# Splitting the folded weights ahead of the routed value columns, with one pair of filler matmuls in place of two

### Which function is being tuned?

```python
q = x @ Wq.T + bq
k = x @ Wk.T + bk
v = x @ Wv.T + bv
a = q @ k.T * scale + spatial_encoding + edge_encoding
return jax.nn.softmax(a, axis=-1) @ v
...
for e in range(E):
    h = jax.nn.relu(xf @ w1[e] + b1[e]) @ w2[e] + b2[e]
    y = _layernorm(xf + h, gamma[e], beta[e])
    w = jnp.sum(jnp.where(idx == e, gates, 0.0), axis=-1)
    out = out + w[:, None] * y
...
x = x + _L0_gnn_ref(_layernorm(x, axis=-1), adj, adj, Wq, bq, Wk, bk, Wv, bv)
x = x + _L0_ffn_ref(_layernorm(x, axis=-1)[None], router_w, w1, b1, w2, b2, gamma, beta)[0]
```

### Which lines change?

ScalarE splits the folded q-k weights and the shift column (`take_fold`) as soon as the folds and the router's column sums are there, ahead of the copies of key tiles 1 and 2; the centred router and the routed values come in a `take_route` of their own, behind those copies. VectorE centres the router ahead of the moments of tiles 3 and 4, takes the low parts in the same new order, and has three other steps exchanged: the shift of tiles 3 and 4 between key tiles 1 and 2, and key tile 3 ahead of the shift of tiles 5 to 7. ScalarE's copies of the biases come behind the normalising of tile 3. TensorE has one filler in place of two, and its first value matmul waits on `route_ready` in place of `fold_ready`. The load of `b1_rows` waits for the biases. The three new semaphores' declarations are left out here.

```diff
@@ -362,7 +365,7 @@
                     .then_inc(w2_loaded, 16)
             sp.dma_start(norm_sb[:].rearrange("p e a d -> p (e a d)"), norm_rows.rearrange("(o e) a d -> o (e a d)", o=1)
                          .broadcast_to((P, E * 3 * D))).then_inc(norm_loaded, 16)
-            sp.wait_ge(fold_ready, 1)
+            sp.wait_ge(bias_ready, 1)
             sp.dma_start(b1_rows[:], b1).then_inc(b1_loaded, 16)
 
             def store_tile(t, rows):
@@ -446,8 +449,9 @@
                         pe.matmul(psum[:, 4, a:a + 1], wqk_sb[:, 1, o, at], wqk_sb[:, 0, o, D:D + 1],
                                   start=(o == 0), stop=(o == DC - 1))
                 for o in range(DC):
-                    pe.matmul(psum[:, 4, DC:DC + 1], wqk_sb[:, 0, o, D:D + 1].broadcast_to((P, P)),
-                              wqk_sb[:, 1, o, D:D + 1], start=(o == 0), stop=(o == DC - 1))
+                    m = pe.matmul(psum[:, 4, DC:DC + 1], wqk_sb[:, 0, o, D:D + 1].broadcast_to((P, P)),
+                                  wqk_sb[:, 1, o, D:D + 1], start=(o == 0), stop=(o == DC - 1))
+                m.then_inc(biases_done, 1)
 
             def route_values():
 
@@ -494,8 +498,8 @@
             turn_xn(1)
             turn_xn(2)
             route_values()
-            keep_busy(2)
-            pe.wait_ge(fold_ready, 1)
+            keep_busy(1)
+            pe.wait_ge(route_ready, 1)
             for t in range(T - 2):
                 values(t)
                 if t + 3 < T:
@@ -698,13 +702,17 @@
             def take_fold():
 
                 dve.wait_ge(fold_hi_ready, 1)
-                dve.tensor_tensor(wv_lo[:, :, AT_U:AT_U + E], psum[:, 4, 32:32 + DC * E].rearrange("p (c e) -> p c e", c=DC),
-                                  wv_hi[:, :, AT_U:AT_U + E].bitcast(F32), ALU.subtract)
-                dve.tensor_tensor(wv_lo[:, :, AT_W:AT_W + E], wrc[:], wv_hi[:, :, AT_W:AT_W + E].bitcast(F32), ALU.subtract)
                 dve.scalar_tensor_tensor(wv_lo[:, :, AT_SHIFT], psum[:, 5:5 + DC, D], QK_SCALE,
                                          wv_hi[:, :, AT_SHIFT].bitcast(F32), ALU.mult, ALU.subtract)
                 dve.scalar_tensor_tensor(qk_lo[:], psum[:, 5:5 + DC, 0:D], QK_SCALE,
                                          qk_hi[:].bitcast(F32), ALU.mult, ALU.subtract).then_inc(fold_ready, 1)
+
+            def take_route():
+
+                dve.wait_ge(route_hi_ready, 1)
+                dve.tensor_tensor(wv_lo[:, :, AT_W:AT_W + E], wrc[:], wv_hi[:, :, AT_W:AT_W + E].bitcast(F32), ALU.subtract)
+                dve.tensor_tensor(wv_lo[:, :, AT_U:AT_U + E], psum[:, 4, 32:32 + DC * E].rearrange("p (c e) -> p c e", c=DC),
+                                  wv_hi[:, :, AT_U:AT_U + E].bitcast(F32), ALU.subtract).then_inc(route_ready, 1)
 
             def take_v(t):
                 dve.wait_ge(v_hi_ready, t + 1)
@@ -732,18 +740,19 @@
             find_shift(1)
             take_xT(0)
             split_wv()
+            centre_router()
             dve.wait_ge(x34_loaded, 16)
             find_moments(2)
-            centre_router()
+            take_fold()
             take_xT(1)
+            find_shift(2)
             take_xT(2)
-            take_fold()
-            find_shift(2)
+            take_route()
             dve.wait_ge(x57_loaded, 16)
             find_moments(3)
             take_v(0)
+            take_xT(3)
             find_shift(3)
-            take_xT(3)
             take_v(1)
             take_xT(4)
             dve.wait_ge(x_loaded, 32)
@@ -1048,14 +1057,22 @@
 
             def take_fold():
 
+                act.wait_ge(colsum_done, 1)
+                act.activation(wv_hi[:, :, AT_SHIFT], psum[:, 5:5 + DC, D], ACT.Copy, scale=QK_SCALE)
+                act.activation(qk_hi[:], psum[:, 5:5 + DC, 0:D], ACT.Copy, scale=QK_SCALE).then_inc(fold_hi_ready, 1)
+
+            def take_route():
+
                 act.wait_ge(wrc_ready, 1)
                 act.activation(wv_hi[:, :, AT_W:AT_W + E], wrc[:], ACT.Copy)
                 act.wait_ge(fold_done, 1)
                 act.activation(wv_hi[:, :, AT_U:AT_U + E], psum[:, 4, 32:32 + DC * E].rearrange("p (c e) -> p c e", c=DC),
-                               ACT.Copy)
-                act.activation(wv_hi[:, :, AT_SHIFT], psum[:, 5:5 + DC, D], ACT.Copy, scale=QK_SCALE)
-                act.activation(qk_hi[:], psum[:, 5:5 + DC, 0:D], ACT.Copy, scale=QK_SCALE).then_inc(fold_hi_ready, 1)
-                act.wait_ge(fold_ready, 1)
+                               ACT.Copy).then_inc(route_hi_ready, 1)
+
+            def take_biases():
+
+                act.wait_ge(route_ready, 1)
+                act.wait_ge(biases_done, 1)
                 act.activation(bv_logit[:], psum[:, 4, 16:16 + E], ACT.Copy)
                 act.activation(q_bias[:], psum[:, 4, 0:DC], ACT.Copy, scale=QK_SCALE)
                 act.activation(bias_dot[:], psum[:, 4, DC:DC + 1], ACT.Copy, scale=QK_SCALE).then_inc(bias_ready, 1)
@@ -1077,10 +1094,12 @@
             split_wv()
             normalise(1)
             normalise(2)
+            take_fold()
             take_xnT(1)
             take_xnT(2)
-            take_fold()
+            take_route()
             normalise(3)
+            take_biases()
             for t in range(T - 2):
                 take_v(t)
                 if t + 4 < T:
```

More of the change, by code:

```diff
@@ L242, in block_kernel @@
         fold_done = sem("fold_done")
+        biases_done = sem("biases_done")
+        route_hi_ready = sem("route_hi_ready")
+        route_ready = sem("route_ready")
         fold_hi_ready = sem("fold_hi_ready")
```

### What did one profiled run look like?

One profiled execution on the slowest core, in us unless ns is written; L12 is line 12 of the kernel. 1 busy time (PEld: TensorE's weight loads), 2 busy tenths in 40 slices (PEclk: granted clock), 3 DMA queues, 4 the chain that ended last, 5 costly groups with the idle time before them and its releaser, 6 DMA issues. The chain is left out here.

```text
span 376.2 us, 9199 instructions
## 1 busy us (share of the span) xinstructions
PE 342.3 (91%) x2594; PEld 322.1 (86%) x2594; DVE 281.9 (75%) x821; ACT 223.1 (59%) x519; POOL 193.7 (51%) x278
## 2 busy tenths in 40 slices
PE   8999999999999845999999999999999999999930
PEld 4778899999999734799999999999999999999930
DVE  4655467777777669259989889889889889889870
ACT  4665544444444302088878887887887887887800
POOL 1192000000100001557988887887887877886842
PEclk9999999999999995599999999999999999999985
DMA  8999943333332105146677666666666676676212
GB/s 252 339 348 354 406 133 104 102 102 102 115 102 70 43 30 219 34 141 224 172 183 231 149 220 190 149 221 182 153 229 182 149 224 178 153 230 166 30 15 28
DMA packets 29567, 62.58 MB, mean 166 GB/s; under 512 B 2464, under 2 KB 19710, under 8 KB 29424
## 3 DMA queue, kind: packets, MB, share of 16 engines
q1 hardware_dynamic: 22912, 53.74, 43.5%
q0 software_dynamic: 5568, 7.61, 11.1%
q10 hardware_dynamic: 1072, 1.05, 0.9%
HBM read 55.69 MB, written 6.71 MB: 166 GB/s over the span
## 5 line engine op out<-in xcount | busy, mean ns | idle before, releaser
L617 PE MATMUL psum<-xT_slot,w_now 128*128 128x128 f32 x928 | 111.6, 279 | 2.9 <-ACT xT_slot L1160 1.7
L617 PEld LDWEIGHTS psum<-xT_slot,w_now 128*128 128x128 f32 x928 | 107.2, 194 | 8.1 <-issue 4.8
L1255 POOL TENSOR_TENSOR rstd<-var,minus_half 128x1 f32<-128x1 f32 x40 | 55.6, 1390 | 94.9 <-DVE var L821 93.3
L1169 ACT ACTIVATE hT_sb<-psum,b_tiles 128x128 f32<-128x128 f32 x232 | 65.8, 366 | 30.2 <-PE psum L617 16.8
L1293 POOL TENSOR_TENSOR xb_slot<-x_slot,norm_sb 128x256 f32 (+1 forms) x29 | 47.7, 1645 | 5.9 <-PE psum L606 5.8
L1305 POOL DMA_INDIRECT out<-y_out,row_now x29 | 47.8, 1650 | 5.5 <-issue 5.5
L1286 POOL DMA_INDIRECT x_slot<-xf_rows,token_now x27 | 36.1, 1338 | 7.7 <-DVE y_out L965 7.3
L977 DVE TENSOR_TENSOR w_lo_even<-w_sb,w_hi_even 128x1024 fp32r<-128x1024 f32 x30 | 37.1, 1238 | 0.5 <-issue 0.5
L626 PE MATMUL psum<-w_hi_even,h_hi_even 128*128 128x256 f32 x120 | 35.1, 293 | 2.0 <-DVE h_lo_even L986 2.0
L1155 ACT ACTIVATE w_hi_even<-w_sb 128x2048 fp32r x15 | 28.7, 1912 | 11.7 <-POOL tile_expert_i L1275 5.1
L961 DVE SCALAR_TENSOR_TENSOR y_mid<-y_mid,rstd,norm_sb 128x256 f32<-128x256 f32 x29 | 21.7, 748 | 18.0 <-POOL rstd L1255 18.0
(11 more groups left out here) (185 smaller groups left out, 811.2 us busy)
## 6 DMA issues: line engine op xcount, KB each, us to landing
w_now<-w SPq DMA_DIRECT2D x29, 1024.0 KB, 5.2
w_sb<-w SPq DMA_DIRECT2D x8, 1024.0 KB, 12.0
adj_sb<-adj SPq DMA_DIRECT2D x10, 677.0 KB, 4.3
norm_sb<-norm_rows SPq DMA_DIRECT2D x1, 3072.0 KB, 16.8
out<-x_res SPq DMA_DIRECT2D x11, 128.0 KB
xf_rows<-xf_now SPq DMA_DIRECT2D x10, 128.0 KB
x_res<-x SPq DMA_DIRECT2D x3, 256.0 KB, 5.1
wqk_sb<-wqk ACTq DMA_DIRECT2D x1, 516.0 KB, 4.0
```

The lines of the kernel that those rows point to most:

```text
L617: m = pe.matmul(psum[:, 2 * u + b, f * P:(f + 1) * P], w1_now[:, u, c, at:at + P], xT_slot[:, c, :], start=(c == 0), stop=(c == DC - 1))
L1169: m = act.activation(hT_sb[:, c * P:(c + 1) * P], psum[:, 2 * u + b, f * P:(f + 1) * P], ACT.Relu, bias=bias[:, c:c + 1])
L1255: pool.tensor_tensor(rstd2[:], var2[:], minus_half[:, 0:1], ALU.pow).then_inc(done, 1)
```

### How fast was the old version?

| what | before |
|---|---|
| median of 3 runs | 378.2 us (377.59 to 379.76) |
| the profiled execution's own time | 378.04 us |
| its span, first to last instruction | 376.2 us |
| TensorE busy, share of the span | 342.3 us, 91% |
| VectorE, ScalarE, GpSimd busy | 281.9, 223.1, 193.7 us |
| mean granted TensorE clock | 0.958 |

### Faster or slower?

Run time stayed within half a per cent, down by 0.36%.

| | before | after |
|---|---|---|
| median | 378.61 us (22 runs) | 377.41 us (22 runs) |
| lowest | 377.59 us | 376.11 us |
| ratio | | 0.9964, 95% interval 0.9948 to 0.9981 |
| the profiled execution | 378.04 us, span 376.2 us | 379.57 us, span 377.8 us |

The kernel became faster by 0.36%, which is 1.4 us with an interval of 0.7 to 2.0 us: within half a per cent, as forecast. One of the 22 runs of after, 436.44 us at a mean clock of 0.738, is in the slow state and not in the ratio. The profiled execution of after is one of its longer ones, though: its 379.57 us are above the median of the kernel before. Its page shows why at once, in the row of the granted clock: the second of 40 slices (9.4 to 18.9 us) has a 6 where the kernel before has a 9.

What follows compares the result with a forecast made beforehand. TensorE was taken to set the pace, its fillers and VectorE's low part together holding the first value matmul. 378.2 us less 1.0 us for the earlier start gave 377.2 us, 8 times in 10 between 376.0 and 378.5.

Steps and rivals of the forecast that it cites:

- within half a per cent: Whole kernel: time within 0.5% of the kernel before, chance 0.76; faster by over 0.5% 0.17, slower by over 0.5% 0.07.
- The size, 1.0 us: Start of the value matmuls: the first one moves from 13.52 to about 12.55 us, 1.0 us earlier.
- the two listed fillers: Ahead of the value matmuls: removing two of four listed fillers saves 0.98 us, ending them at about 12.57 us.
- the wait on VectorE: First value matmul's wait for VectorE's low part: gone, as the routed columns finish by about 12.3 us.
- The two conditions: Before the first value matmul: fillers end at 13.55 us, VectorE's low part of the folded weights at 13.46 us.
- The rival of late normalised tiles: Value tiles: TensorE stands some 0.4 us at each of six, 1.4 us lost, 379.6 us; no separate chance given.
- what follows moves with it: After the first value matmul: later work shifts along, read from attention, TensorE busy 20 of 20 us early there.

### Why was the prediction right, and where it missed?

- **Main cause: two waits that ended nearly together were both moved.** The kernel became faster because the stream of value matmuls starts 1.2 us earlier (the second one at 12.59 us against 13.75), and that took both parts of the change. Before, the fillers ended at 13.55 us and the low part of the folded weights at 13.46 us, and the first value matmul started at 13.52 us. Taking out one filler alone left the start at 13.52 us, with TensorE idle for 0.71 us, and the time at a ratio of 1.0005 (0.9982 to 1.0027). Splitting the folded weights first but keeping both fillers gave 1.0025 (1.0000 to 1.0049). The two together gave 0.9964 (0.9948 to 0.9981), and in a second set of runs 0.9977 (0.9953 to 1.0001). Neither half of the change gained any time that the runs show.
- **The size, 1.0 us, held, partly by errors that cancel.** In an execution of the changed kernel with full clock in the projections, the second value matmul started at 12.59 us against 13.75, the first score at 28.47 against 29.59, the first expert slot at 156.68 against 157.72: a lead of 1.0 to 1.2 us through projections, attention and routing. The forecast priced the two listed fillers taken out at 0.98 us, half of 1.96; they were worth 0.85 us (1.96 us for four, 1.11 for two): they are listed with 0.59 to 0.68 us each but start 0.43 us apart. The fillers also began 0.07 us earlier. The other 0.24 us, an estimate, come from the wait on VectorE: the changed kernel's second value matmul came 0.04 us ahead of the listed end of the fillers, by which it could have come at 13.51 us before, and it came at 13.75. By this estimate VectorE's low part, not the fillers, held the start before, and the new order alone is worth 0.2 to 0.3 us, too little for the runs to show. The two conditions lie close in the changed kernel as well: the forecast had the fillers end 0.3 us behind the low part and release the first value matmul at 12.55 us, but it is listed from 12.23 us, right behind the low part at 12.18, and only the second one shows the fillers, by about 0.13 us (0.36 us behind the first, 0.23 before). Taking out the last filler too changed nothing that shows (377.78 us against 377.74).
- **The rival of late normalised tiles had no weight.** It said that the new order of VectorE's steps would keep TensorE waiting between the value tiles and turn the gain into a loss of 1.4 us. From the end of the fillers to the first score TensorE stood idle 0.77 us in all (15.13 us busy of 15.90), and 0.69 us before (15.36 of 16.05). The exchanged steps on VectorE neither cost nor won anything that shows.
- **The step "what follows moves with it" held on the whole, but not in every pair of executions.** It was read from attention alone. In the pair of traces with full clock in the projections the two spans end 0.6 us apart, 375.6 and 376.2 us: TensorE idles in routing and runs at half clock, the clock came back at 160 us in both, and the first slot, 1.04 us earlier, took 5.33 us in place of 4.84. Another pair can tell otherwise: in six traces of five kernels the clock came back 0.8 to 3.3 us into the first expert slot (2.3 us in the kernel before, 1.9 and 3.3 us in two executions of the changed kernel), and from that slot's start to the end of the span it took 217.9 us at 0.8 us, 218.5 at 2.3 and 218.9 at 3.3. That spread of 1.0 us is nearly as large as the effect of the change, so the medians have to judge: 377.41 against 378.61 us, and 377.74 against 378.92, 1.2 us both times.
- **What was left out: the clock in the projections.** The forecast took the full clock there for granted. In one execution of the changed kernel it was at half from 11.3 to 18.1 us, the first score came at 31.89 in place of 28.47 us (0.8 us of that were lost before the fillers, to later loads and the fall of the clock), and the run took 379.57 us, at a mean clock of 0.949. It fell as well in traces of the kernel before with one filler and of the new order with both. Of the 35 later runs of the kernel before itself, 13 had a mean clock of 0.951 or less; that the half clock lay in the projections there is likely, not shown. In the four traced executions where the clock fell between 11 and 13 us, of four kernels, TensorE had been busy for 3.90 to 4.12 of the 4.50 us from 5.5 to 10 us, waiting for loads and normalised tiles; in the two where it stayed full, for 4.43 and 4.50 us. All of that lies ahead of the fillers that the change removes.
- **What stays open.** The ratio means 1.4 us with an interval of 0.7 to 2.0 us, and the interval of the second set of runs just reaches no gain. The new order with both fillers took 380.08 us, 2.3 us more than the changed kernel in the same series, and the 0.85 us of the fillers explain less than half of that. Executions of the changed kernel at 376.1 to 376.7 us, which lie up to 1.5 us below the fastest of the kernel before (377.59), were not traced.

### What carries over to other kernels?

Where two conditions release a stage within 0.1 us of each other, price a change by the later of the two after the change: moving one of them alone gained nothing that showed here, moving both gave a start 1.0 to 1.2 us earlier. Take the price of a filler from the distance between starts, not from its share of the busy time. Where TensorE idles in a later stage, look at when the clock comes back: one pair of traces can show a lead grown or shrunk by half a microsecond there, and only the medians of many runs tell what is left of it. And where the granted clock differs between two profiled executions, compare another pair before explaining the difference by the change.

### What did the runs show of the hardware?

The granted clock of the same kernel differed from execution to execution: full from 10 to 20 us in one, half from 11.3 to 18.1 us in another. TensorE was listed as busy without a gap from 10 us on in the latter; its idle time came earlier, 0.60 us in the 4.50 us ahead of 10 us, against 0.07 us where the clock stayed full. After the routing stage, in which TensorE hardly works, the clock came back at 158.7 to 162.6 us in six traces, 0.8 to 3.3 us after the first expert slot had begun; that slot's 32 matmuls took 4.13 us in the first case and 5.33 us in the last. Value matmuls of 274 columns started 228 ns apart at half clock and 128 ns apart at full clock.
